# Row-scale reciprocals inside the Householder steps, and a scaled diagonal written by ScalarE

## The chip, the cores and the metric

One Trainium2 chip, all 8 cores of it, each running the same program on its own 8 of 64 graphs. The weights and the adjacency matrix are the same on every core, so each core repeats the eigen-decomposition in full. The metric is device time in microseconds (us) of the slowest core; all data are float32.

## What is computed

Four residual layers on `x` (64 graphs, 128 nodes, 128 features), each followed by a layer norm. Layer 0 is two graph convolutions followed by LSTMs over windows of 1 to 4 nodes. Layer 1 needs the eigenvectors `U` of the normalised Laplacian of the adjacency matrix, and this is where the change lies:

```python
deg = jnp.sum(A, axis=0) + jnp.sum(A, axis=1) - jnp.diagonal(A)
d_inv_sqrt = jnp.where(deg > 0, jax.lax.rsqrt(deg), 0.0)
L_norm = d_inv_sqrt[:, None] * (jnp.diag(deg) - A) * d_inv_sqrt[None, :]
_, U = jnp.linalg.eigh(L_norm)
agg = jnp.einsum('mn,bnd->bmd', U.T, features)
out = jax.nn.relu(agg @ W1 + b1) @ W2 + b2
return jnp.einsum('nm,bmd->bnd', U, out)
```

Layer 2 is a graph convolution split by the parts of the adjacency matrix, layer 3 causal attention.

## The kernel before

The work of a core has five stages. (1) The Laplacian is set up. (2) A Householder reduction of 126 steps (`NSTEP`; N is 128) makes it tridiagonal. (3) Three sweeps count the eigenvalues below 8 shifts per partition, each narrowing the interval of every eigenvalue; the elementwise products of the LSTMs are put into slots between the sweep's instructions, and PE and ACT compute the LSTM's gates beside it. (4) The eigenvectors are made and refined twice. (5) The remaining layers follow. In stages 2 to 4 one long program of VectorE (DVE) sets the order, written out by hand: every instruction raises a semaphore, and a later instruction waits for the count that it needs. `own(...)` raises a semaphore and goes on; `step(...)` (L702) raises one and waits for it before the next instruction.

**A Householder step** (L767 to L826), on every engine: DVE updates the matrices `Q` and `B` with the previous step's vector (L760, L764); ACT sums the squares of the row's tail (L292 to L296), and from step k = 63 on DVE makes the full sum itself (L781); POOL takes its square root, the norm (L418). Meanwhile DVE makes a product with `Q` (L788), a test of the pivot (L792), a product with `B` (L795), the half-turned pivot (L797), and the sign (L799). Then it needs the norm (L800 to L802):

```python
v.wait_ge(norm_done, k + 1)      # from POOL
v.wait_ge(hh_own, at_half)       # from L797, on DVE itself
at_bv = own(v.scalar_tensor_tensor(minus_bv, norm2[:, :], half_turned, sumsq[:, :], ALU.mult, ALU.subtract))
```

`inv_gam` holds, for each row, one over the row's scale; step k writes its column k + 1 (L804, or ACT at L301 in each fourth step, the rescaling ones, where k % 4 is 3). The scales themselves, `gam_rep`, are needed singly in the rescaling steps (L821 makes that one column) and as a whole after the loop.

**After the loop** (L833 to L867) DVE alone works: the reciprocal of 127 columns of `inv_gam` (L833), the diagonal `D_rep` (L835, L840, where the last entry comes from PE's last product), the off-diagonal `E_rep` (L836 to L838: all columns as products, then each fourth one overwritten by a copy), bounds on the eigenvalues (L843 to L850), and then both divided by the width of the spectrum (L852 to L862). `level_D` holds the scaled diagonal in both directions (L856, L859) and `level_n` the negated squares of the off-diagonal (L861, L862). The first sweep begins with L1035 and L940; L940 is the first reader of `level_D`. When L840 has emptied PE's result bank, PE may start on the LSTM's gates (`qt_read`). ACT waits in its own order: the copy of the transposed `Q` (L308), then a spread of `level_n` into the sweep's table (L311), then the gates (L325).

Of the kernel before, what the change touches and what calls it, by code (L numbers as in the profile page):

```python
# [16 lines left out]
ALU = mybir.AluOpType  # L17
ACT = mybir.ActivationFunctionType
# [3 lines left out]
N = 128  # L22
# [5 lines left out]
H = N // 2  # L28
# [10 lines left out]
RESCALE = 4  # L39
# [8 lines left out]
NSTEP = N - 2  # L48
WIDTH = 4.0
# [3 lines left out]
def build(nc, x, adj, Wg0, bg0, Wg1, bg1, Wih, Whh, bih, bhh, W1, b1, W2, b2, W3, b3, Wqkv, Wo, out):  # L53
# [3 lines left out]
    with ExitStack() as ctx:  # L57
        sbuf = lambda name, shape: ctx.enter_context(nc.sbuf_tensor(name, shape, F32))
        sem = lambda name: ctx.enter_context(nc.semaphore(name))
        bank = [ctx.enter_context(nc.psum_tensor(f"bank{i}", [128, 512], F32)) for i in range(8)]  # L60
# [16 lines left out]
        xrow = [sbuf(f"xrow{i}", [N, N]) for i in range(2)]  # L77
        inv_gam, gam_rep = sbuf("inv_gam", [N, N]), sbuf("gam_rep", [N, N])
# [8 lines left out]
        D_rep, E_rep, NE2 = sbuf("D_rep", [N, N]), sbuf("E_rep", [N, N]), sbuf("NE2", [N, N])  # L87
# [7 lines left out]
        level_D, level_n = sbuf("level_D", [N, 2, N]), sbuf("level_n", [N, 2, N])  # L95
# [77 lines left out]
        z2_done, root_done = sem("z2_done"), sem("root_done")  # L173
        twist_chain, sweep_chain, narrow = sem("twist_chain"), sem("sweep_chain"), sem("narrow")
        levels_set, levels_spread = sem("levels_set"), sem("levels_spread")
        cmp_ready, cmp_summed, cmp_read = sem("cmp_ready"), sem("cmp_summed"), sem("cmp_read")
        lam_in, lam_out, vec_signed, vt_ready, eig_done = (sem(n) for n in
            ("lam_in", "lam_out", "vec_signed", "vt_ready", "eig_done"))
# [81 lines left out]
        def _(act):  # L260
# [46 lines left out]
            act.wait_ge(qt_done, 1)  # L307
            act.activation(QT[:, :], bank[7][:, N:2 * N], ACT.Copy).then_inc(qt_read, 1)  # L308

            act.wait_ge(levels_set, 1)  # L310
            act.activation(G[:, PAIRS:H // 2, 0, 0, :, :], spread_n(slice(PAIRS, H // 2)), ACT.Copy).then_inc(levels_spread, 1)  # L311

# [386 lines left out]
        def _(v):  # L699
            n = [0]  # L700

            def step(ins):  # L702

                n[0] += 1
                ins.then_inc(e_vec, 1)
                v.wait_ge(e_vec, n[0])
# [44 lines left out]
            def own(ins):  # L751
                nonlocal own_count
                own_count += 1
                ins.then_inc(hh_own, 1)
                return own_count
# [11 lines left out]
            for k in range(NSTEP):  # L767
                q = k + 1
                row, nxt = xrow[k % 2], xrow[(k + 1) % 2]
                before = xrow[(k + 1) % 2][:, k:N]  # L770
                y = bank_y[k % 2][:, q:N]
                pivot, x_q = row[:, q:q + 1], row[:, q:N]
                rescale = k % RESCALE == RESCALE - 1
                gamma = gam_rep[:, k:k + 1]
                beta = beta_big if rescale else inv_gam[:, k + 1:k + 2]
                z = 2 if rescale else 1
                if k > 0:
                    at_Q = update_Q(before, k - 1)
                if q >= SUMS_ON_VECTOR:
                    v.wait_ge(x_ready, k + 1)  # L780
                    v.scalar_tensor_tensor(AU[:, q:N], x_q, 4.0, x_q, ALU.mult, ALU.mult, accum_out=sumsq4[:, :])\  # L781
                        .then_inc(sumsq_done, 1)
                if k > 0:
                    update_B(before, k - 1)
                    v.wait_ge(hh_own, at_Q)
                else:
                    v.wait_ge(x_ready, 1)
                v.scalar_tensor_tensor(zt[:, q:N], Q[:, q:N], gamma if rescale else 1.0, x_q, ALU.mult, ALU.mult,  # L788
                                       accum_out=prod[:, z:z + 1]).then_inc(w_ready, 1)
                if k > 0 and k % RESCALE == 0:  # L790
                    v.wait_ge(gamma_set, k // RESCALE)
                at_g = own(v.scalar_tensor_tensor(at_most, inv_gam[:, k:k + 1], -ZERO, pivot, ALU.mult, ALU.is_gt))  # L792
                if k > 0:
                    v.wait_ge(B_updated, k)
                own(v.scalar_tensor_tensor(dxs[:, q:N], Bm[:, q:N], 1.0, x_q, ALU.mult, ALU.mult, accum_out=prod[:, 0:1]))  # L795
                v.wait_ge(hh_own, at_g)
                at_half = own(v.scalar_tensor_tensor(half_turned, at_most, -0.5, pivot, ALU.add, ALU.mult))  # L797
                v.wait_ge(tail_and_sum_set, k + 1)
                at_signs = own(v.scalar_tensor_tensor(flipped, tail[:, :], NONE, at_most, ALU.is_le, ALU.not_equal))  # L799
                v.wait_ge(norm_done, k + 1)  # L800
                v.wait_ge(hh_own, at_half)
                at_bv = own(v.scalar_tensor_tensor(minus_bv, norm2[:, :], half_turned, sumsq[:, :], ALU.mult, ALU.subtract))  # L802
                v.wait_ge(hh_own, at_signs)
                ins = v.scalar_tensor_tensor(beta, flipped, -0.5, norm2[:, :], ALU.add, ALU.mult)  # L804
                beta_made = (beta_set, k // RESCALE + 1) if rescale else (hh_own, own_count + 1)
                if rescale:
                    ins.then_inc(beta_set, 1)
                else:
                    own(ins)
                v.wait_ge(hh_own, at_bv)  # L810
                own(v.reciprocal(minus_c, minus_bv))  # L811
                v.wait_ge(*beta_made)
                at_pivot = own(v.tensor_tensor(pivot, pivot, beta, ALU.subtract))
                v.wait_ge(y_done, k + 1)
                if rescale:
                    v.wait_ge(prod_set, k // RESCALE + 1)
                at_diff = own(v.scalar_tensor_tensor(diff, BQ[:, :, q], beta, prod[:, 0:2], ALU.mult, ALU.subtract))  # L817
                v.wait_ge(hh_own, at_pivot)
                at_step = own(v.scalar_tensor_tensor(junk_v[:, q:N], y, minus_c, x_q, ALU.mult, ALU.mult, accum_out=step_y))  # L819
                if k % RESCALE == RESCALE - 2:  # L820
                    own(v.reciprocal(gam_rep[:, k + 1:k + 2], inv_gam[:, k + 1:k + 2]))  # L821
                v.wait_ge(hh_own, at_diff)
                v.scalar_tensor_tensor(upd[:, :], diff, -1.0, minus_c.broadcast_to([N, 2]), ALU.mult, ALU.mult)\  # L823
                    .then_inc(upd_ready, 1)
                v.wait_ge(hh_own, at_step)
                v.scalar_tensor_tensor(nxt[:, q:N], x_q, step_y, y, ALU.mult, ALU.add).then_inc(x_ready, 1)  # L826
# [3 lines left out]
            v.sem_inc(q_final, 1)  # L830


            step(v.reciprocal(gam_rep[:, 0:N - 1], inv_gam[:, 0:N - 1]))  # L833
            for i in range(2):
                v.tensor_tensor(D_rep[:, i:N - 1:2], xrow[i][:, i:N - 1:2], gam_rep[:, i:N - 1:2], ALU.mult)  # L835
            v.tensor_tensor(E_rep[:, NSTEP:N - 1], gam_rep[:, NSTEP:N - 1], xrow[NSTEP % 2][:, N - 1:N], ALU.mult)  # L836
            step(v.tensor_tensor(E_rep[:, 0:NSTEP], inv_gam[:, 1:N - 1], gam_rep[:, 0:NSTEP], ALU.mult))
            step(v.tensor_copy(E_rep[:, RESCALE - 1:NSTEP:RESCALE], inv_gam[:, RESCALE:N - 1:RESCALE]))  # L838
            v.wait_ge(qt_done, 1)
            step(v.tensor_copy(D_rep[:, N - 1:N], bank[4][:, 0:1]))  # L840
            v.sem_inc(qt_read, 1)

            step(v.scalar_tensor_tensor(sizes[:, 1:N + 1], E_rep[:, :], -1.0, E_rep[:, :], ALU.mult, ALU.max))  # L843
            step(v.tensor_tensor(zup[:, :], sizes[:, 1:N + 1], sizes[:, 0:N], ALU.add))
            v.tensor_tensor(gam[:, :], D_rep[:, :], zup[:, :], ALU.subtract)
            step(v.tensor_tensor(dxs[:, :], D_rep[:, :], zup[:, :], ALU.add))
# [2 lines left out]
            step(v.scalar_tensor_tensor(es[:, 2:3], es[:, 1:2], 2e-5, es[:, 0:1], ALU.add, ALU.subtract))  # L849
            step(v.reciprocal(es[:, 17:18], es[:, 2:3]))  # L850
            by_width = es[:, 17:18]
            v.tensor_scalar(es[:, 14:15], es[:, 2:3], 1.0 / WIDTH, None, ALU.mult)  # L852
            v.tensor_scalar(es[:, 15:16], by_width, WIDTH, None, ALU.mult)

            v.tensor_scalar(E_rep[:, :], E_rep[:, :], by_width, WIDTH, ALU.mult, ALU.mult)
            v.tensor_scalar(level_D[:, 0, :], D_rep[:, :], by_width, WIDTH, ALU.mult, ALU.mult)  # L856
            step(v.tensor_scalar(es[:, 0:1], es[:, 0:1], -1e-5, by_width, ALU.add, ALU.mult))
            v.tensor_tensor(NE2[:, :], E_rep[:, :], E_rep[:, :], ALU.mult)
            v.tensor_scalar(level_D[:, 1, :], D_rep[:, ::-1], by_width, WIDTH, ALU.mult, ALU.mult)  # L859
            step(v.tensor_scalar(es[:, 0:1], es[:, 0:1], WIDTH, -FIRST_STEP, ALU.mult, ALU.add))  # L860
            v.tensor_scalar(level_n[:, 0, 1:N], NE2[:, 0:N - 1], E2_MIN, -1.0, ALU.max, ALU.mult)  # L861
            v.tensor_scalar(level_n[:, 1, :], NE2[:, ::-1], E2_MIN, -1.0, ALU.max, ALU.mult).then_inc(levels_set, 1)  # L862
# [170 lines left out]

            v.wait_ge(wt_done, 8)
            step(v.tensor_copy(G[:, 0:PAIRS, 0, 0, :, :], spread_n(slice(0, PAIRS))))  # L1035
            link = sweep(((12,), (4, 5, 11), (4, 5, 11, 12), (7, 8, 9, 10, 11, 12, 13, 14)))


# [401 lines left out]
```

## Time and profile before

| | |
|---|---|
| median of 3 runs | 475.78 us (475.71 to 475.85) |
| the profiled execution | 479.35 us; its slowest core spans 477.5 us from the first to the last instruction |
| spans of the 8 cores | 471.8 to 477.5 us |
| DVE busy | 426.2 us, 89% of the span |
| PE, ACT, POOL busy | 51%, 33%, 19% |
| stage 2, the Householder loop | 10 to 288.5 us |
| between the loop and the first sweep | 288.5 to 295.2 us |

The profile names engine, line and operation of every instruction with its start and its duration. A duration runs until the result is written; the next instruction of the same engine can start earlier. What an instruction costs its engine is therefore read from start to start where nothing is waited for, and from end to start where the next one waits for its result.

### The profile page before, as it was taken

What the parts mean: (1) busy time and instruction counts of PE and PEld (TensorE: products, weight loads), DVE (VectorE), ACT (ScalarE), POOL (GpSimd) and SP (SyncE); (2) the same over time, 40 slices, a digit from 0 to 9 for tenths busy, and PEclk for the clock granted to TensorE, in tenths of its full rate; (3) what the DMA queues carried; (4) which work ended last, traced back from release to release, by engine and by line L of the source; (5) the groups of instructions that cost most, each with busy time, mean ns of one, the idle gap of its engine ahead of it and who ended that gap; (6) DMA issues with size and microseconds to landing.
All of it is one profiled execution on the core that took longest, in us unless ns stands there. A gap on an engine that the chain in (4) does not pass through costs nothing.

```text
span 477.5 us, 6395 instructions; the slowest of 8 cores (471.8 to 477.5 us)
## 1 busy us (share of the span) xinstructions
PE 244.1 (51%) x964; PEld 191.6 (40%) x964; DVE 426.2 (89%) x3283; ACT 158.8 (33%) x725; POOL 92.0 (19%) x167
## 2 busy tenths in 40 slices
PE   3345555565544444343333326588676400579983
PEld 1234444444332333232222223367666300467973
DVE  5999999999999999999999999997999999974365
ACT  1343443343444433332323233452333300004242
POOL 5222222222222222322222220000000000103201
PEclk9999999999999999999999999596897755568887
DMA  6500000000000000000000000000000000000001
GB/s 156 143 2 1 0 2 1 1 0 1 1 1 2 1 0 1 1 1 1 2 1 1 1 1 1 0 2 0 1 1 1 1 1 1 0 1 1 1 0 44
DMA packets 5149, 4.48 MB, mean 9 GB/s; under 512 B 466, under 2 KB 4084, under 8 KB 5108
## 3 DMA queue, kind: packets, MB, share of 16 engines
q1 hardware_dynamic: 5108, 4.08, 3.2%
q14 instruction: 34, 0.28, 0.2%
q8 instruction: 7, 0.11, 0.1%
HBM read 3.56 MB, written 0.52 MB: 9 GB/s over the span
## 4 chain that ended last, share of the span: by engine, by line
DVE 64%; PE 16%; POOL 10%; issue 5%; ACT 4%; POOLq 0%; DVEq 0%; ACTq 0%
POOL norm L418 9%; DVE xrow L826 6%; DVE hc L802 5%; DVE junk_v L819 5%; DVE hc L817 4%; PE bank L569 4%; DVE BQ L760 4%; PE bank L627 3%; DVE hc L811 3%; ACT junk_a L292 3%; DVE BQ L764 2%; PE bank L576 2%; DVE zt L788 2%; DVE upd L823 2%; DVE terms L1005 2%
## 5 line engine op out<-in xcount | busy, mean ns | idle before, releaser
L536 PE MATMUL bank<-BQ,prod 128*128 128x127 f32 (+62 forms) x252 | 86.9, 442 | 154.6 <-DVE zt L788 154.6
L536 PEld LDWEIGHTS bank<-BQ,prod 128*128 128x128 f32 x252 | 63.1, 311 | 182.9 <-DVE zt L788 181.8
L418 POOL TENSOR_TENSOR norm<-sumsq,half_col 128x1 f32<-128x1 f32 x126 | 72.7, 577 | 206.9 <-ACT junk_a L292 112.1
L294 ACT ACTIVATE junk_t<-xrow 128x126 f32<-128x126 f32 (+62 forms) x126 | 31.2, 247 | 79.3 <-DVE xrow L826 79.2
L569 PE MATMUL bank<-hid,WihT 128*128 128x128 f32 (+3 forms) x144 | 43.3, 463 | 12.3 <-DVE hid L901 10.6
L292 ACT ACTIVATE junk_a<-xrow 128x127 f32<-128x127 f32 (+62 forms) x63 | 17.8, 283 | 81.0 <-DVE xrow L826 79.9
L569 PEld LDWEIGHTS bank<-hid,WihT 128*128 128x128 f32 x144 | 32.4, 241 | 20.5 <-DVE hid L901 12.1
L325 ACT ACTIVATE gates<-bank,b_col 128x128 f32<-128x128 f32 (+3 forms) x72 | 27.4, 426 | 28.0 <-PE bank L576 22.1
L802 DVE SCALAR_TENSOR_TENSOR hc<-norm,hc,sumsq 128x1 f32<-128x1 f32 x126 | 27.7, 220 | 9.6 <-POOL norm L418 0.8
L764 DVE SCALAR_TENSOR_TENSOR BQ<-xrow,upd,BQ 128x127 f32<-128x127 f32 (+62 forms) x126 | 35.4, 281 | 0.0
L826 DVE SCALAR_TENSOR_TENSOR xrow<-xrow,hc,bank 128x127 f32<-128x127 f32 (+62 forms) x126 | 35.3, 280 | 0.0
L760 DVE SCALAR_TENSOR_TENSOR BQ<-xrow,upd,BQ 128x127 f32<-128x127 f32 (+62 forms) x126 | 35.2, 280 | 0.0
L819 DVE SCALAR_TENSOR_TENSOR junk_v<-bank,hc,xrow 128x127 f32<-128x127 f32 (+62 forms) x126 | 35.0, 278 | 0.0
L795 DVE SCALAR_TENSOR_TENSOR dxs<-BQ,xrow 128x127 f32<-128x127 f32 (+62 forms) x126 | 27.5, 218 | 0.0
L296 ACT ACTIVATE sumsq<-sumsq 128x1 f32<-128x1 f32 x126 | 24.5, 195 | 0.0
L427 POOL TENSOR_TENSOR es<-es,nhalf 128x1 f32<-128x1 f32 x1 | 0.5, 548 | 119.4 <-DVE gam L1170 119.4
L294 ACT ACTIVATION_READ_ACCUMULATOR junk_t<-xrow 128x1 f32 x126 | 23.5, 186 | 0.0
L576 PE MATMUL bank<-hprev,WhhT 128*128 128x128 f32 (+2 forms) x96 | 18.9, 349 | 8.3 <-DVE hprev L901 8.3
L1005 DVE TENSOR_TENSOR terms<-wnat,polys 128x64 f32<-128x64 f32 x96 | 21.2, 221 | 1.0
L576 PEld LDWEIGHTS bank<-hprev,WhhT 128*128 128x128 f32 x96 | 16.8, 226 | 10.6 <-DVE hprev L901 10.0
L788 DVE SCALAR_TENSOR_TENSOR zt<-BQ,xrow 128x127 f32<-128x127 f32 (+47 forms) x95 | 21.0, 221 | 0.0
L811 DVE RECIPROCAL hc<-hc 128x1 f32<-128x1 f32 x126 | 20.7, 164 | 0.0
(377 smaller groups left out, 675.8 us busy)
## 6 DMA issues: line engine op xcount, KB each, us to landing
xs<-in_x SPq DMA_DIRECT2D x2, 256.0 KB, 3.9
out<-wnat SPq DMA_DIRECT2D x4, 128.0 KB, 2.1
W_sb<-in_L_gnn_W SPq DMA_DIRECT2D x1, 192.0 KB, 3.5
Wqkv_sb<-in_L_gnn_Wqkv SPq DMA_DIRECT2D x1, 192.0 KB, 3.9
Wg_sb<-in_L_gnn_Wg SPq DMA_DIRECT2D x2, 64.0 KB
W_sb<-in_L_gnn_W SPq DMA_DIRECT2D x2, 64.0 KB, 2.5
adj_sb<-in_adj SPq DMA_DIRECT2D x1, 64.0 KB, 1.7
Wo_sb<-in_L_gnn_Wo SPq DMA_DIRECT2D x1, 64.0 KB, 2.5
```

The costliest lines, as they stand in the source:

```text
L292: act.activation(junk_a[:, q:N], xrow[k % 2][:, q:N], ACT.Square, scale=2.0, accum_out=sumsq4[:, :])\
L294: act.activation(junk_t[:, q + 1:N], xrow[k % 2][:, q + 1:N], ACT.Square, accum_out=tail[:, :])
L418: pool.tensor_tensor(norm2[:, :], sumsq4[:, :], half_col[:, :], ALU.pow).then_inc(norm_done, 1)
L536: pe.matmul(bank_y[k % 2][:, q:N], prod[:, z:z + 1].broadcast_to([N, N]), BQ[:, 0, q:N], start=True, stop=True)\
L569: mm = pe.matmul(out_k[k].rearrange("p (b w) -> p b w", w=nw), WihT[:, 4 * (p - 1) + gate, :], windows(p, L, s), start=True, stop=s == 0)
L576: pe.matmul(out_k[k], WhhT[:, 4 * (p - 1) + gate, :], hprev[L][:, 0:w], start=False, stop=True).then_inc(gate_done, 1)
L760: return own(v.scalar_tensor_tensor(Q[:, k + 1:N], x_q, upd[:, 1:2], Q[:, k + 1:N], ALU.mult, ALU.add))
L764: v.scalar_tensor_tensor(Bm[:, k + 1:N], x_q, upd[:, 0:1], Bm[:, k + 1:N], ALU.mult, ALU.add)\
L802: at_bv = own(v.scalar_tensor_tensor(minus_bv, norm2[:, :], half_turned, sumsq[:, :], ALU.mult, ALU.subtract))
L811: own(v.reciprocal(minus_c, minus_bv))
L819: at_step = own(v.scalar_tensor_tensor(junk_v[:, q:N], y, minus_c, x_q, ALU.mult, ALU.mult, accum_out=step_y))
L826: v.scalar_tensor_tensor(nxt[:, q:N], x_q, step_y, y, ALU.mult, ALU.add).then_inc(x_ready, 1)
```

## The change

The reciprocals of columns 0 to 123 move into the 62 steps from k = 64 on, two columns in each, behind L799 and ahead of the wait for the norm; three columns stay after the loop. After the loop `E_rep` is written in disjoint parts (one column, two columns, 31 groups of three, and the copy of each fourth) and its magnitudes are taken before `D_rep` is made; the copy of the last diagonal entry raises `qt_read` itself and nothing waits for it. `level_D` is written by ACT from a scale that DVE hands over, and DVE waits for both halves just before the first sweep.

```diff
@@ act, ahead of the spread of level_n
+            act.wait_ge(width_set, 1)
+            act.activation(level_D[:, 0, :], D_rep[:, :], ACT.Copy, scale=es[:, 15:16]).then_inc(diagonal_set, 1)
+            act.activation(level_D[:, 1, :], D_rep[:, ::-1], ACT.Copy, scale=es[:, 15:16]).then_inc(diagonal_set, 1)
             act.wait_ge(levels_set, 1)
@@ vector, in the Householder step
                 at_signs = own(v.scalar_tensor_tensor(flipped, tail[:, :], NONE, at_most, ALU.is_le, ALU.not_equal))
+                if k >= H:
+                    done = slice(2 * (k - H), 2 * (k - H) + 2)
+                    own(v.reciprocal(gam_rep[:, done], inv_gam[:, done]))
                 v.wait_ge(norm_done, k + 1)
@@ vector, after the loop
-            step(v.reciprocal(gam_rep[:, 0:N - 1], inv_gam[:, 0:N - 1]))
+            ROWS_LEFT = 2 * (NSTEP - H)
+            step(v.reciprocal(gam_rep[:, ROWS_LEFT:N - 1], inv_gam[:, ROWS_LEFT:N - 1]))
+            groups = NSTEP // RESCALE * RESCALE
+            by_group = lambda a: a.rearrange("p (g r) -> p g r", r=RESCALE)
+            v.tensor_tensor(E_rep[:, NSTEP:N - 1], gam_rep[:, NSTEP:N - 1], xrow[NSTEP % 2][:, N - 1:N], ALU.mult)
+            v.tensor_tensor(E_rep[:, groups:NSTEP], inv_gam[:, groups + 1:NSTEP + 1], gam_rep[:, groups:NSTEP], ALU.mult)
+            v.tensor_tensor(by_group(E_rep[:, 0:groups])[:, :, 0:RESCALE - 1], by_group(inv_gam[:, 1:groups + 1])[:, :, 0:RESCALE - 1],
+                            by_group(gam_rep[:, 0:groups])[:, :, 0:RESCALE - 1], ALU.mult)
+            step(v.tensor_copy(E_rep[:, RESCALE - 1:NSTEP:RESCALE], inv_gam[:, RESCALE:N - 1:RESCALE]))
+            step(v.scalar_tensor_tensor(sizes[:, 1:N + 1], E_rep[:, :], -1.0, E_rep[:, :], ALU.mult, ALU.max))
             for i in range(2):
                 v.tensor_tensor(D_rep[:, i:N - 1:2], xrow[i][:, i:N - 1:2], gam_rep[:, i:N - 1:2], ALU.mult)
-            v.tensor_tensor(E_rep[:, NSTEP:N - 1], gam_rep[:, NSTEP:N - 1], xrow[NSTEP % 2][:, N - 1:N], ALU.mult)
-            step(v.tensor_tensor(E_rep[:, 0:NSTEP], inv_gam[:, 1:N - 1], gam_rep[:, 0:NSTEP], ALU.mult))
-            step(v.tensor_copy(E_rep[:, RESCALE - 1:NSTEP:RESCALE], inv_gam[:, RESCALE:N - 1:RESCALE]))
             v.wait_ge(qt_done, 1)
-            step(v.tensor_copy(D_rep[:, N - 1:N], bank[4][:, 0:1]))
-            v.sem_inc(qt_read, 1)
-            step(v.scalar_tensor_tensor(sizes[:, 1:N + 1], E_rep[:, :], -1.0, E_rep[:, :], ALU.mult, ALU.max))
+            v.tensor_copy(D_rep[:, N - 1:N], bank[4][:, 0:1]).then_inc(qt_read, 1)
             step(v.tensor_tensor(zup[:, :], sizes[:, 1:N + 1], sizes[:, 0:N], ALU.add))
...
             by_width = es[:, 17:18]
+            v.tensor_scalar(es[:, 15:16], by_width, WIDTH, None, ALU.mult).then_inc(width_set, 1)
             v.tensor_scalar(es[:, 14:15], es[:, 2:3], 1.0 / WIDTH, None, ALU.mult)
-            v.tensor_scalar(es[:, 15:16], by_width, WIDTH, None, ALU.mult)
             v.tensor_scalar(E_rep[:, :], E_rep[:, :], by_width, WIDTH, ALU.mult, ALU.mult)
-            v.tensor_scalar(level_D[:, 0, :], D_rep[:, :], by_width, WIDTH, ALU.mult, ALU.mult)
             step(v.tensor_scalar(es[:, 0:1], es[:, 0:1], -1e-5, by_width, ALU.add, ALU.mult))
             v.tensor_tensor(NE2[:, :], E_rep[:, :], E_rep[:, :], ALU.mult)
-            v.tensor_scalar(level_D[:, 1, :], D_rep[:, ::-1], by_width, WIDTH, ALU.mult, ALU.mult)
             step(v.tensor_scalar(es[:, 0:1], es[:, 0:1], WIDTH, -FIRST_STEP, ALU.mult, ALU.add))
...
             step(v.tensor_copy(G[:, 0:PAIRS, 0, 0, :, :], spread_n(slice(0, PAIRS))))
+            v.wait_ge(diagonal_set, 2)
             link = sweep(((12,), (4, 5, 11), (4, 5, 11, 12), (7, 8, 9, 10, 11, 12, 13, 14)))
```

## Rows read from the trace of the kernel before

**Rows 1.** The page's chain of work that ended last, shares by engine

```profile
DVE 64%; PE 16%; POOL 10%; issue 5%; ACT 4%; POOLq 0%; DVEq 0%; ACTq 0%
```

**Rows 2.** Timeline, steps 64 and 123 (start us, duration us, engine, line, operation)

```profile
160.09 0.55 POOL L418 TENSOR_TENSOR norm<-sumsq,half_col 128x1 f32<-128x1 f32 x1 [1.75 <-DVE AU L781]
160.50 0.15 DVE L797 SCALAR_TENSOR_TENSOR hc<-hc,xrow 128x1 f32<-128x1 f32 x1
160.57 0.15 DVE L799 SCALAR_TENSOR_TENSOR hc<-tail,hc 128x1 f32<-128x1 f32 x1
160.77 0.22 DVE L802 SCALAR_TENSOR_TENSOR hc<-norm,hc,sumsq 128x1 f32<-128x1 f32 x1
...
283.28 0.15 DVE L799 SCALAR_TENSOR_TENSOR hc<-tail,hc 128x1 f32<-128x1 f32 x1
283.48 0.22 DVE L802 SCALAR_TENSOR_TENSOR hc<-norm,hc,sumsq 128x1 f32<-128x1 f32 x1
```

**Rows 3.** Timeline, steps 73 and 125

```profile
180.15 0.64 POOL L418 TENSOR_TENSOR norm<-sumsq,half_col 128x1 f32<-128x1 f32 x1 [1.75 <-DVE AU L781]
180.59 0.16 DVE L799 SCALAR_TENSOR_TENSOR hc<-tail,hc 128x1 f32<-128x1 f32 x1
180.83 0.22 DVE L802 SCALAR_TENSOR_TENSOR hc<-norm,hc,sumsq 128x1 f32<-128x1 f32 x1
...
286.99 0.15 DVE L799 SCALAR_TENSOR_TENSOR hc<-tail,hc 128x1 f32<-128x1 f32 x1
287.26 0.22 DVE L802 SCALAR_TENSOR_TENSOR hc<-norm,hc,sumsq 128x1 f32<-128x1 f32 x1
```

**Rows 4.** Timeline, step 78, the reciprocal that the loop already has

```profile
192.53 0.16 DVE L821 RECIPROCAL gam_rep<-inv_gam 128x1 f32<-128x1 f32 x1
192.60 0.14 DVE L823 SCALAR_TENSOR_TENSOR upd<-hc 128x2 f32<-128x2 f32 x1
```

**Rows 5.** Timeline, from the loop's end to the bounds of the spectrum

```profile
288.54 0.95 DVE L833 RECIPROCAL gam_rep<-inv_gam 128x127 f32<-128x127 f32 x1
...
289.52 0.28 ACT L308 ACTIVATE QT<-bank 128x128 f32<-128x128 f32 x1 [2.69 <-PE bank L545]
289.52 0.36 DVE L835 TENSOR_TENSOR D_rep<-xrow,gam_rep 128x64 f32<-128x64 f32 x2
...
289.87 0.28 DVE L837 TENSOR_TENSOR E_rep<-inv_gam,gam_rep 128x126 f32<-128x126 f32 x1
290.19 0.20 DVE L838 COPY E_rep<-inv_gam 128x31 f32<-128x31 f32 x1
290.42 0.16 DVE L840 COPY D_rep<-bank 128x1 f32<-128x1 f32 x1
...
290.73 0.29 DVE L843 SCALAR_TENSOR_TENSOR cmpb<-E_rep 128x128 f32<-128x128 f32 x1 [0.15 <-DVE D_rep L840]
...
291.39 0.29 DVE L845 TENSOR_TENSOR gam<-D_rep,zup 128x128 f32<-128x128 f32 x1
```

**Rows 6.** Timeline, the division by the width and the start of the sweep

```profile
292.95 0.28 DVE L855 TENSOR_SCALAR E_rep<-E_rep,es 128x128 f32<-128x128 f32 x1
293.15 0.28 DVE L856 TENSOR_SCALAR level_D<-D_rep,es 128x128 f32<-128x128 f32 x1
293.34 0.21 DVE L857 TENSOR_SCALAR es<-es 128x1 f32<-128x1 f32 x1
...
293.58 0.29 DVE L858 TENSOR_TENSOR NE<-E_rep 128x128 f32<-128x128 f32 x1
...
294.56 0.52 ACT L311 ACTIVATE wnat<-level_n 128x384 f32<-128x384 f32 x1 [4.76 <-DVE level_n L862]
...
295.23 0.29 DVE L940 TENSOR_TENSOR wnat<-level_D,shifts 128x128 f32<-128x128 f32 x1
```

**Rows 7.** Timeline, step 90, two neighbours on DVE

```profile
217.55 0.22 DVE L802 SCALAR_TENSOR_TENSOR hc<-norm,hc,sumsq 128x1 f32<-128x1 f32 x1
217.90 0.16 DVE L804 SCALAR_TENSOR_TENSOR inv_gam<-hc,norm 128x1 f32<-128x1 f32 x1
```

More of the change, by code:

```diff
@@ L175, in build @@
         levels_set, levels_spread = sem("levels_set"), sem("levels_spread")
+        width_set, diagonal_set = sem("width_set"), sem("diagonal_set")
         cmp_ready, cmp_summed, cmp_read = sem("cmp_ready"), sem("cmp_summed"), sem("cmp_read")
```

## The prediction

> **What bounds the kernel now.** I read the chain of work that ended last first: DVE makes up 64% of it, PE 16%, POOL 10% [rows 1]. Where the change lies, in the Householder loop, behind it and in the sweeps, DVE is the engine that the others follow, so an instruction that leaves DVE's own path there is worth its time, and one put onto it costs its time unless DVE was waiting. The second view is the timeline of DVE in single steps. It answers two questions: how long DVE stands still between L799 and L802, where the reciprocals are to go, and what ends the stillness. The third is the timeline from L833 to L940, where every instruction follows the one before it.
>
> **The wait for the norm.** In step 64, L802 starts 0.20 us behind L799, though POOL's norm had ended at 160.64, 0.13 before [rows 2]. So POOL doesn't end this wait. L797 ended at 160.65, and L802 starts 0.12 behind that. The same delay is seen at L843, which starts 0.15 behind L840's end, with a semaphore operation of its own in the program between them; where a result is waited for by the instruction itself, the next starts 0.03 behind (L838 ends at 290.39, L840 starts at 290.42) [rows 5]. L802 has two waits, of which one must be handled apart, and I read the 0.20 as that: L797's end, and 0.12 until DVE's queue goes on. Of the 62 steps from 64 on, 22 are of this kind, the first at step 64 and the last at step 123, both with 0.20 [rows 2]. In the other 40, from step 73 to step 125, it is 0.24 to 0.27, and at step 73 L802 starts 0.04 behind the norm's end at 180.79 [rows 3]. There POOL decides.
>
> **The reciprocal's price.** L799 starts 0.07 behind L797 [rows 2], and L823 starts 0.07 behind the one-column reciprocal ahead of it, although that one's duration is 0.16 [rows 4]. A column more costs (0.95 - 0.16) / 126 = 0.0063 us, from the 127 columns of L833 [rows 4, 5]. So two columns should keep DVE for 0.07 + 0.01 = 0.08. The reciprocal starts 0.07 behind L799 and is out of the way at 0.15. That is 0.05 ahead of L802 in the 22 steps and some 0.10 ahead in the 40. I cost it at nothing: what hides it is the 0.12 between L797's end and L802, and POOL's norm. If that cover is gone, the price has two ends. The lower is 0, since no instruction leaves the step, so there is nothing to gain. The upper is the reciprocal in series: it starts when L799 has ended (0.15), takes 0.16 + 0.01 = 0.17, and L802 starts at 0.32 instead of 0.20 and 0.255. That is 22 x 0.12 + 40 x 0.065 = 5.2 us. I take 0, because the row that it is nearest to, a reciprocal of one column, shows 0.07 and not its duration [rows 4]. What is queued behind it on DVE is L802 and with it the step; PE's product, started by L788, doesn't wait for it, and the semaphore counts that L804 and L811 wait for are reached in any case before they could start.
>
> The Trainium skill, "VectorE: DVE Perf Modes", section "The DRAIN you can't avoid", says that the next Vector instruction can't issue until the pipe of the one before it is empty. By that rule the reciprocal would stand in series, and the time would be that of the second rival below. The starts 0.07 apart at durations of 0.15 and 0.16 speak against it here.
>
> **After the loop, up to L845.** Before, from L833 (288.54) to L845 (291.39) it takes 2.85 us [rows 5]. After, piece by piece:
> - the reciprocal of three columns, 0.16 + 2 x 0.0063 = 0.17, and 0.03 until the next starts: 0.20 (L833 takes 0.98 so);
> - products of one and of two columns, 0.07 each: 0.14;
> - the groups of three, 93 columns: the two halves of L835 and the one column of L836 take 0.35 from 289.52 to 289.87 [rows 5], so 64 columns take 0.14 and 93 about 0.17. A pattern of threes might stream worse; the bound is L837's whole duration, 0.28;
> - the copy, 0.20 + 0.03 = 0.23, and the magnitudes: L843 and L844 take 0.66 together [rows 5], so 0.33;
> - the two halves of the diagonal, 0.28, and its last column from PE's bank, between 0.07 and L840's 0.16; I take 0.08. Its product has long been there: ACT's L308, which waits for the same event, started at 289.52, and the copy comes at about 289.9;
> - the sums, 0.33.
>
> That makes 1.76, so L845 starts 1.09 earlier (0.9 to 1.1 by the bounds). What went is the long reciprocal (0.78), 33 columns fewer in a product that nobody now waits for, one wait for a result, and the operation that raised `qt_read` by itself. PE starts on the gates about 0.6 earlier, less than DVE's gain, which costs nothing as long as the first gates are ready before their slot in the sweep; and ACT, which reads those gates, had stood idle for 4.76 us ahead of L311 [rows 6].
>
> **The scaled diagonal.** L856 goes: L857 would start when L856 did, which is 0.19 [rows 6]. L859 is the same operation on as many columns and goes too: 0.20, as from L855 to L856. In sum 0.39. On ACT two activations of 128 columns come in. One costs between L308's 0.28 and L311's 0.52 for 384 columns [rows 5, 6]. The scale is written before L855 starts, so at 292.95 - 1.09 = 291.86 at the latest, and is there by 292.04; both halves are done between 292.6 and 293.1. DVE needs them at L940, now at 295.23 - 1.09 - 0.39 = 293.75. So the new wait is met 0.65 to 1.15 early, and the spread of `level_n` that is queued behind the two on ACT, released at about 293.1, loses 0.1 at most, long ahead of its reader in the second segment of the sweep. If the wait did end last, L940 and the whole sweep would stand behind it.
>
> **The sum.** 1.09 + 0.39 - 0 = 1.48 us. From L940 on nothing is changed; the later waits for gates are for chains that DVE's own products start, so they move along. The profiled execution took 479.35 us, 1.85 more than its span and 3.57 (0.75%) more than the median; 1.48 of 479.35 is 1.47 of the median. 475.78 - 1.47 = 474.3 us, 0.31% faster. A measurement of this kernel can tell about 0.2%, here 0.95 us, so below 474.83 it counts as faster and above 476.73 as slower.
>
> One thing no row prices: L804 of step 90 starts 0.13 behind L802's end without a releaser [rows 7], and 62 more instructions may move, add or remove such gaps. I allow three of them either way, 0.4.
>
> **Rivals.**
> - *The norm comes later.* The same square root takes POOL 0.55 in step 64 and 0.64 in step 73 [rows 2, 3], so what DVE does beside it can hold it. If it were held until the reciprocal's end, at 0.07 + 0.17 = 0.24 behind L799, L802 would start at 0.28 instead of 0.255 in the 40 steps: 1.0 us, which leaves 475.3, within 0.2%. For it: the two durations. Against it: in step 64 the norm ended while L799 was under way, and with the shortest duration. 13%.
> - *In series.* L802 starts only when the reciprocal has ended: 5.2 - 1.47 = 3.7 us slower, 479.5. The place is the gap between L799 and L802 in all 62 steps. It turns from gain to loss once a step loses 24 ns (1.47 / 62), and is over the bound of what can be told at 39 ns. For it: only the closeness, 0.05 us of room in 22 steps. Against it: the 0.07 of [rows 4]. With weaker forms of it, in which L802 is put off by half as much (477 us), 14%.
> - *The diagonal isn't ready, or something else starts the sweep.* ACT would have to need over 0.65 more than its dearer bound; then most of the 0.39 and some of the rest is handed back: 475.0 or so. Against it: ACT's long idleness. 5%.
>
> **How the numbers follow.** The forecast has 68%, and with its own bounds (0.2 of the tail, 0.4 of the gaps) it spans 473.9 to 474.8. The first and third rival, 18% together, lie within 0.2%; the second, 14%, is slower. The range 473.8 to 476.0 takes in the forecast and the two rivals within 0.2% and leaves out the series rival and the ends of the others, some 2 in 10.
>
> **What would show it.** In the changed profile: the two-column reciprocal starts 0.07 behind the sign operation (L799 now), and the operation that reads the norm (L802 now) still 0.20 (22 steps) or 0.24 to 0.27 behind it; norms of 0.55 to 0.64; the reciprocal of three columns with 0.17, and some 1.76 from its start to the difference that is L845 now; ACT's two scaled copies of at most 0.52 each ahead of the spread; and no idle time ahead of the first sweep. The forecast is wrong if the steps from 64 on are longer than before by over 24 ns on average, or if DVE stands idle ahead of the sweep's first instruction.

## The result and the profile after

The changed kernel takes 474.09 us in the median (473.97 to 474.32), the kernel before 475.81 beside it: a ratio of 0.9964, with a 95% interval of 0.9951 to 0.9977. That is 1.72 us less; 474.3 was forecast. On the chip of the last experiments it was 473.74 against 475.60, 0.9959 [0.9947, 0.9972].

The spans of the two profiles differ by more, 477.5 against 472.2 us, and that is not the change. Views of busy time by stretch show it, from DVE's last reduction of the eigenvectors (L1342 before) on: the stretch and its length, then busy time and instructions of PE, PE's weight loads, DVE, ACT and POOL, the granted clock of PE, the DMA share and GB/s. First the kernel before, then the changed one:

```profile
427.80:475.30 47.50, 39.94 (x258) 34.90 (x258) 25.20 (x102) 17.38 (x40) 11.09 (x10) 0.83 0.02 6
```

```profile
425.80:470.30 44.50, 35.25 (x258) 30.20 (x258) 25.11 (x102) 17.42 (x40) 11.09 (x10) 0.98 0.02 7
```

(Both stretches end some 2 us short of the last instruction; to that it is 49.8 us from L1342 on before, at a granted clock of 0.82, and 46.4 after, at 0.96.) The same 258 products take 39.94 us of PE at a granted clock of 0.83 and 35.25 at 0.98, nearly all of it at the upper of the clock's two levels, 2.4 GHz. The 0.83 lies between the levels: from 434 to 474 us the kernel before stands at 0.81. Ahead of the stage, from 400 us on, PE was busy for half of the time in both kernels, at a granted clock of 0.52 and 0.54, close to the lower level, 1.2 GHz; why one then got less than the other isn't shown. In the experiments from the loop's part to the swapped waits every kernel, the one before among them, has runs with more and with less of the clock, mostly some 3 us apart, so what is a matter of tenths is read from the stretches ahead of that stage, and a ratio stands beside it.

Ahead of that stage, L1342's counterpart starts at 425.81 instead of 427.78. Of these 1.97 us, 1.50 arise behind the loop and 0.28 in the steps from 64 on. The rest is not the change's: from the sweep's first instruction to that reduction the cores of the two profiles take anything from 130.0 to 132.6 us.

**In the steps.** The changed kernel's timeline, steps 64 and 73, against [rows 2] and [rows 3] (L422 is POOL's norm, L803 the sign, L806 the new reciprocal, L809 the reader of the norm):

```profile
160.22 0.55 POOL L422 TENSOR_TENSOR norm<-sumsq,half_col 128x1 f32<-128x1 f32 x1 [1.75 <-DVE AU L785]
160.70 0.15 DVE L803 SCALAR_TENSOR_TENSOR hc<-tail,hc 128x1 f32<-128x1 f32 x1
160.77 0.15 DVE L806 RECIPROCAL gam_rep<-inv_gam 128x2 f32<-128x2 f32 x1
160.89 0.22 DVE L809 SCALAR_TENSOR_TENSOR hc<-norm,hc,sumsq 128x1 f32<-128x1 f32 x1
...
180.26 0.64 POOL L422 TENSOR_TENSOR norm<-sumsq,half_col 128x1 f32<-128x1 f32 x1 [1.62 <-DVE AU L785]
180.70 0.15 DVE L803 SCALAR_TENSOR_TENSOR hc<-tail,hc 128x1 f32<-128x1 f32 x1
180.77 0.16 DVE L806 RECIPROCAL gam_rep<-inv_gam 128x2 f32<-128x2 f32 x1
180.94 0.22 DVE L809 SCALAR_TENSOR_TENSOR hc<-norm,hc,sumsq 128x1 f32<-128x1 f32 x1
```

The reciprocal starts 0.07 behind the sign. The reader of the norm starts 0.19 and 0.24 behind the sign, as before, and the norm takes 0.55 and 0.64, as before. Over the 22 steps the mean distance is 0.197 (0.196 before), over the 40 it is 0.254 (0.253).

**After the loop.** The changed kernel's timeline, against [rows 5] and [rows 6]:

```profile
288.39 0.18 DVE L841 RECIPROCAL gam_rep<-inv_gam 128x3 f32<-128x3 f32 x1
...
288.60 0.16 DVE L844 TENSOR_TENSOR E_rep<-gam_rep,xrow 128x1 f32<-128x1 f32 x1
...
288.75 0.25 DVE L846 TENSOR_TENSOR E_rep<-inv_gam,gam_rep 128x93 f32<-128x93 f32 x1
288.91 0.19 DVE L848 COPY E_rep<-inv_gam 128x31 f32<-128x31 f32 x1
289.14 0.29 DVE L849 SCALAR_TENSOR_TENSOR cmpb<-E_rep 128x128 f32<-128x128 f32 x1
...
289.46 0.36 DVE L851 TENSOR_TENSOR D_rep<-xrow,gam_rep 128x64 f32<-128x64 f32 x2
289.74 0.15 DVE L853 COPY D_rep<-bank 128x1 f32<-128x1 f32 x1
289.81 0.28 DVE L854 TENSOR_TENSOR zup<-cmpb 128x128 f32<-128x128 f32 x1
...
290.13 0.29 DVE L855 TENSOR_TENSOR gam<-D_rep,zup 128x128 f32<-128x128 f32 x1
...
291.69 0.28 DVE L865 TENSOR_SCALAR E_rep<-E_rep,es 128x128 f32<-128x128 f32 x1
291.75 0.40 ACT L312 ACTIVATE level_D<-D_rep,es 128x128 f32<-128x128 f32 x1 [2.11 <-DVE es L862]
...
292.06 0.39 ACT L313 ACTIVATE level_D<-D_rep,es 128x128 f32<-128x128 f32 x1
292.13 0.29 DVE L867 TENSOR_TENSOR NE<-E_rep 128x128 f32<-128x128 f32 x1
...
292.92 0.52 ACT L315 ACTIVATE wnat<-level_n 128x384 f32<-128x384 f32 x1 [0.47 <-DVE level_n L870]
...
293.58 0.29 DVE L948 TENSOR_TENSOR wnat<-level_D,shifts 128x128 f32<-128x128 f32 x1
```

From the reciprocal to the first difference (L845 before, L855 now) it takes 1.74 us instead of 2.85. From the division of `E_rep` (L855, now L865) to the sweep's first instruction it takes 1.89 instead of 2.28. ACT has both halves of the diagonal at 292.45, 1.1 us ahead of L948, and stands idle for 0.47 more before it spreads `level_n`. From the reciprocal's start to the sweep's it is 5.19 instead of 6.69.

### The profile page after: what moved, and what is told of

The parts are those of the page before. It is cut to its first block, busy times and chain, and to the rows that moved or that the text cites. A ratio compares the mean times of both kernels' runs of the same rounds, so it can differ in the third digit from the quotient of the medians.

```text
span 472.2 us, 6457 instructions; the slowest of 8 cores (469.7 to 472.2 us)
## 1 busy us (share of the span) xinstructions
PE 239.1 (51%) x964; PEld 186.1 (39%) x964; DVE 428.5 (91%) x3344; ACT 160.0 (34%) x727; POOL 92.0 (19%) x167
## 4 chain that ended last, share of the span: by engine, by line
DVE 74%; PE 11%; POOL 6%; issue 4%; ACT 4%; POOLq 0%; DVEq 0%; ACTq 0%
DVE xrow L833 6%; DVE hc L809 5%; DVE junk_v L826 5%; POOL norm L422 5%; DVE hc L824 4%; DVE BQ L764 4%; DVE BQ L768 4%; ACT junk_a L293 3%; DVE hc L818 3%; DVE zt L792 3%; PE bank L573 3%; DVE terms L1013 2%; DVE dxs L799 2%; DVE upd L830 2%; PE bank L631 2%
## 5 line engine op out<-in xcount | busy, mean ns | idle before, releaser
L540 PE MATMUL bank<-BQ,prod 128*128 128x127 f32 (+62 forms) x252 | 86.9, 442 | 154.4 <-DVE zt L792 154.4
L540 PEld LDWEIGHTS bank<-BQ,prod 128*128 128x128 f32 x252 | 63.1, 311 | 182.7 <-DVE zt L792 181.6
L422 POOL TENSOR_TENSOR norm<-sumsq,half_col 128x1 f32<-128x1 f32 x126 | 72.7, 577 | 206.7 <-ACT junk_a L293 112.2
L809 DVE SCALAR_TENSOR_TENSOR hc<-norm,hc,sumsq 128x1 f32<-128x1 f32 x126 | 27.7, 220 | 5.8 <-POOL norm L422 0.9
L799 DVE SCALAR_TENSOR_TENSOR dxs<-BQ,xrow 128x127 f32<-128x127 f32 (+62 forms) x126 | 27.6, 219 | 0.0
```

The lines of the kernel that those rows point to most:

```text
L422: pool.tensor_tensor(norm2[:, :], sumsq4[:, :], half_col[:, :], ALU.pow).then_inc(norm_done, 1)
L540: pe.matmul(bank_y[k % 2][:, q:N], prod[:, z:z + 1].broadcast_to([N, N]), BQ[:, 0, q:N], start=True, stop=True)\
```

## The experiments

Each was timed against the kernel before on the same chip. "Steps 64 to 125" is the time from the sign in step 64 to the sign in step 125 in the trace; the kernel before has 126.42 us there, the changed one 126.14 and, in its second profile, 125.91. These are the slowest cores. Over all eight it is 126.33 to 126.47 before and 125.91 to 126.15 in the two profiles of the changed kernel, so the difference of some 0.3 between the two kernels is not scatter.

**The loop's part alone.** The 62 reciprocals are added to the kernel before, and nothing is taken out.

```diff
                 at_signs = own(v.scalar_tensor_tensor(flipped, tail[:, :], NONE, at_most, ALU.is_le, ALU.not_equal))
+                if k >= H:
+                    done = slice(2 * (k - H), 2 * (k - H) + 2)
+                    own(v.reciprocal(gam_rep[:, done], inv_gam[:, done]))
```

> The kernel before with the 62 two-column reciprocals added in the steps from 64 on and nothing else; the long reciprocal after the loop stays, so the same columns are made twice. Theory (hidden in the wait, each keeps DVE 0.08 us of a stillness of 0.20 to 0.27): 475.8 us, no change, and L802's counterpart starts 0.20 or 0.24 to 0.27 behind the sign as before. Rival (in series, 5.2 us): 481. Rival (the norm is held, 1.0 us): 476.8.

Ratio 0.9994 [0.9970, 1.0018]; steps 64 to 125 took 126.12 us (125.97 to 126.16 over the cores), and the mean distance from the sign to the reader was 0.195 and 0.254. So 62 more instructions cost nothing there; the series rival and the held norm, 5.2 and 1.0 us, are out. The steps are even 0.3 shorter than before; where that comes from is said with the gaps below.

**The same work without its cover.** In the changed kernel the reciprocals stand behind the next row's update.

```diff
-                if k >= H:
-                    done = slice(2 * (k - H), 2 * (k - H) + 2)
-                    own(v.reciprocal(gam_rep[:, done], inv_gam[:, done]))
                 v.wait_ge(norm_done, k + 1)
...
                 v.scalar_tensor_tensor(nxt[:, q:N], x_q, step_y, y, ALU.mult, ALU.add).then_inc(x_ready, 1)
+                if k >= H:
+                    done = slice(2 * (k - H), 2 * (k - H) + 2)
+                    own(v.reciprocal(gam_rep[:, done], inv_gam[:, done]))
```

> The changed kernel with the same reciprocals put behind the next row's update, where DVE goes from one instruction to the next without a wait. Theory (the price is 0.07 to 0.08 us each, and only the wait for the norm hides it): 62 x 0.07 to 0.08 = 4.3 to 5.0 us slower than the changed kernel, 478.4 to 479.1. Rival (DVE has room for it anywhere in a step): 474.1.

Ratio 1.0051 [1.0026, 1.0076] against the kernel before. Steps 64 to 125 took 130.12 us, 4.0 more than in the changed kernel. The median step is 0.062 longer, a little under the 0.07 to 0.08, which is 3.8 us in the 61 steps; 0.35 more is a gap ahead of the reader in step 123. Its timeline at the end of step 64:

```profile
161.61 0.28 DVE L830 SCALAR_TENSOR_TENSOR xrow<-xrow,hc,bank 128x63 f32<-128x63 f32 x1
161.81 0.16 DVE L833 RECIPROCAL gam_rep<-inv_gam 128x2 f32<-128x2 f32 x1
161.88 0.26 DVE L764 SCALAR_TENSOR_TENSOR BQ<-xrow,upd,BQ 128x63 f32<-128x63 f32 x1
```

The reciprocal keeps DVE from 161.81 to 161.88, and nothing gives that back. The place makes the change, not the size of the operation.

**The diagonal alone.** The kernel before with ACT's two activations, and L856 and L859 left out.

```diff
+            act.wait_ge(width_set, 1)
+            act.activation(level_D[:, 0, :], D_rep[:, :], ACT.Copy, scale=es[:, 15:16]).then_inc(diagonal_set, 1)
+            act.activation(level_D[:, 1, :], D_rep[:, ::-1], ACT.Copy, scale=es[:, 15:16]).then_inc(diagonal_set, 1)
...
-            v.tensor_scalar(level_D[:, 0, :], D_rep[:, :], by_width, WIDTH, ALU.mult, ALU.mult)
-            v.tensor_scalar(level_D[:, 1, :], D_rep[:, ::-1], by_width, WIDTH, ALU.mult, ALU.mult)
...
+            v.wait_ge(diagonal_set, 2)
```

> The kernel before with the scaled diagonal alone moved to ACT. Theory: L856 and L859 leave DVE's path, 0.39 us, and the new wait is met early: 475.4 us; the sweep's first instruction starts about 0.4 earlier behind the loop's end. Rival (ACT is late with the diagonal, or the sweep's start is set by something else): 475.8 or slower.

The time can't tell: 1.0001 [0.9976, 1.0027]. The timeline can, from the division of `E_rep` to the sweep's first instruction:

```profile
292.91 0.28 DVE L859 TENSOR_SCALAR E_rep<-E_rep,es 128x128 f32<-128x128 f32 x1
...
294.80 0.29 DVE L942 TENSOR_TENSOR wnat<-level_D,shifts 128x128 f32<-128x128 f32 x1
```

1.89 us instead of the 2.28 of [rows 6]: 0.39 less, as worked out.

**The order after the loop alone.** Disjoint parts, magnitudes first, `qt_read` raised by the copy; the reciprocal of 127 columns and DVE's diagonal stay.

```diff
             step(v.reciprocal(gam_rep[:, 0:N - 1], inv_gam[:, 0:N - 1]))
...
+            step(v.scalar_tensor_tensor(sizes[:, 1:N + 1], E_rep[:, :], -1.0, E_rep[:, :], ALU.mult, ALU.max))
             for i in range(2):
...
+            v.tensor_copy(D_rep[:, N - 1:N], bank[4][:, 0:1]).then_inc(qt_read, 1)
...
```

> The kernel before with the order after the loop alone: off-diagonal in disjoint parts, magnitudes ahead of the diagonal, qt_read raised by the copy itself; the long reciprocal of 127 columns and DVE's two scaled diagonals stay. Theory: from the reciprocal's start to the first difference 0.98 + 0.14 + 0.17 + 0.23 + 0.33 + 0.28 + 0.08 + 0.33 = 2.54 instead of 2.85 us, so 0.31 less: 475.5. Rival (the parts in threes stream so badly that the order gives nothing): 475.8.

Again the time can't tell, 0.9994 [0.9967, 1.0022]; the timeline gives 2.52 us from the reciprocal to the first difference, against 2.85 before, so 0.33 for the order. The reciprocal's own share is what is left to the changed kernel's 1.74: 0.78.

```profile
288.46 0.95 DVE L833 RECIPROCAL gam_rep<-inv_gam 128x127 f32<-128x127 f32 x1
...
290.98 0.29 DVE L847 TENSOR_TENSOR gam<-D_rep,zup 128x128 f32<-128x128 f32 x1
```

**How much the wait hides.** The changed kernel with 16, 32 and 48 columns in each step's reciprocal; all but two of them are made again.

```diff
-                    done = slice(2 * (k - H), 2 * (k - H) + 2)
+                    first = max(0, 2 * (k - H) + 2 - COLUMNS)
+                    done = slice(first, first + COLUMNS)
```

(With 16 and 32 columns, `first` is 2 * (k - H) as long as the columns are there.)

> The changed kernel with 16 columns instead of 2 in each step's reciprocal (14 of them made again). Theory (DVE is kept for 0.07 + 15 x 0.0063 = 0.165 us, so the reader of the norm can't start before 0.235 behind the sign): the 22 steps that had 0.20 lose 0.04 each, the 40 with 0.24 to 0.27 nothing: 0.8 us, 474.9. Rival (in series, by full durations): 0.405 behind the sign, 10 us, 484.

> The same with 32 columns. Theory: 0.07 + 0.07 + 31 x 0.0063 = 0.335 us behind the sign; 22 x 0.135 + 40 x 0.08 = 6.2 us, 480.3. Rival (in series): 0.50 behind the sign, 16 us, 490.

Here my theory missed. With 16 columns the reader started 0.233 behind the sign in the 22 steps, as expected, but steps 64 to 125 took 126.08 us, no more than with 2 (ratio to the kernel before 0.9946 [0.9920, 0.9972]). With 32 it started 0.333 and 0.332 behind the sign, as expected, but the steps took 126.71, 0.6 to 0.8 more and not 6.2 (ratio 0.9987 [0.9968, 1.0007]). Step 64 with 32 columns shows where the rest went (L803 the sign, L813 the reader):

```profile
160.49 0.15 DVE L803 SCALAR_TENSOR_TENSOR hc<-tail,hc 128x1 f32<-128x1 f32 x1
160.56 0.34 DVE L810 RECIPROCAL gam_rep<-inv_gam 128x32 f32<-128x32 f32 x1
160.82 0.11 DVE L813 SCALAR_TENSOR_TENSOR hc<-norm,hc,sumsq 128x1 f32<-128x1 f32 x1
160.86 0.14 DVE L815 SCALAR_TENSOR_TENSOR inv_gam<-hc,norm 128x1 f32<-128x1 f32 x1
```

The reader is shown with 0.11 instead of 0.22, and the next instruction follows it by 0.04 instead of 0.14. In the mean its duration fell to 0.118 in the 22 steps and to 0.140 in the 40. So up to 0.1 of it passes while the reciprocal still runs, and what counts is its end. In the 22 steps it ends 0.450 behind the sign, against 0.416 in the changed kernel; in the 40 it ends at 0.473, against 0.474. That gives 22 x 0.034 = 0.75 us and nothing in the 40, which is what was seen. With 16 columns the same holds: the reader's duration is 0.184 in the 22 steps, and it ends at 0.416, where it had ended with 2. To test this new reading, 48 columns:

> The changed kernel with 48 columns in each step's reciprocal (46 of them made again). With 32 columns the reader of the norm started at 0.332 us behind the sign in all steps, as worked out, but its duration fell from 0.220 to 0.131, and the steps hardly grew. Theory (its first 0.09 passes while the reciprocal still runs, so what counts is where it ends): it starts at 0.07 + 0.07 + 47 x 0.0063 = 0.436 and ends at 0.567, against 0.417 in 22 steps and 0.474 in 40 now: 22 x 0.15 + 40 x 0.093 = 7.0 us, 481.1. Rival (the wait hides a reciprocal of any length): 474.1.

479.69 us against 475.60, ratio 1.0086 [1.0072, 1.0099]; steps 64 to 125 took 131.79 us, 5.6 to 5.9 more than the changed kernel's two profiles. Step 73:

```profile
181.54 0.14 DVE L803 SCALAR_TENSOR_TENSOR hc<-tail,hc 128x1 f32<-128x1 f32 x1
181.61 0.44 DVE L808 RECIPROCAL gam_rep<-inv_gam 128x48 f32<-128x48 f32 x1
181.97 0.11 DVE L811 SCALAR_TENSOR_TENSOR hc<-norm,hc,sumsq 128x1 f32<-128x1 f32 x1
182.01 0.14 DVE L813 SCALAR_TENSOR_TENSOR inv_gam<-hc,norm 128x1 f32<-128x1 f32 x1
```

The reader ends at 0.432 + 0.119 = 0.551 in the mean, so 22 x 0.135 + 40 x 0.078 = 6.1 us. The 7.0 expected had put its duration at 0.131; the 6.1 is more than was seen by some 0.3, and as much had gone into gaps in steps 66 and 83 of the changed kernel (told of below), which aren't there in this run. So the size is right and the cover is finite. At 0.0063 per column the ends give room for an estimated 27 columns in the 22 steps (48 - 0.135 / 0.0063) and 36 in the 40 (48 - 0.078 / 0.0063). The starts alone would have given 10 and 19.

**What ends the wait.** Two edits, both in the steps from 64 on. In one the pivot's test stands ahead of the update of `B` and of the product with `Q`, and the half-turned pivot ahead of the product with `B`:

```diff
...
+                if early:
...
+                    at_g = own(v.scalar_tensor_tensor(at_most, inv_gam[:, k:k + 1], -ZERO, pivot, ALU.mult, ALU.is_gt))
                 if k > 0:
                     update_B(before, k - 1)
...
+                if early:
+                    v.wait_ge(hh_own, at_g)
+                    at_half = own(v.scalar_tensor_tensor(half_turned, at_most, -0.5, pivot, ALU.add, ALU.mult))
                 own(v.scalar_tensor_tensor(dxs[:, q:N], Bm[:, q:N], 1.0, x_q, ALU.mult, ALU.mult, accum_out=prod[:, 0:1]))
```

> The changed kernel with the pivot's test and the half-turned pivot (L792 and L797 of before) made ahead of the products with B and Q in the steps from 64 on; the number of instructions is the same. Theory (in 22 steps the wait ends 0.12 behind the half-turned pivot's end, and would now end with the norm or the reciprocal): about 0.05 us less in ten steps and 0.025 in twelve, 0.8 us, 473.3; the reader of the norm starts 0.15 behind the sign in step 64. Rival (something else, such as the sign's own end, sets the 0.20): 474.1, still 0.20.

Ratio to the kernel before 0.9937 [0.9917, 0.9958]; steps 64 to 125 took 125.59 us, 0.3 to 0.55 less than in the changed kernel. Step 64 (L805 the half-turned pivot, L813 the sign, L819 the reader, L540 PE's product, L834 its reader):

```profile
160.07 0.59 POOL L422 TENSOR_TENSOR norm<-sumsq,half_col 128x1 f32<-128x1 f32 x1 [1.75 <-DVE AU L786]
...
160.32 0.15 DVE L805 SCALAR_TENSOR_TENSOR hc<-hc,xrow 128x1 f32<-128x1 f32 x1
...
160.46 0.69 PE L540 MATMUL bank<-BQ,prod 128*128 128x63 f32 x2 [1.61 <-DVE zt L797]
...
160.53 0.16 DVE L813 SCALAR_TENSOR_TENSOR hc<-tail,hc 128x1 f32<-128x1 f32 x1
160.61 0.16 DVE L816 RECIPROCAL gam_rep<-inv_gam 128x2 f32<-128x2 f32 x1
160.70 0.22 DVE L819 SCALAR_TENSOR_TENSOR hc<-norm,hc,sumsq 128x1 f32<-128x1 f32 x1
...
161.04 0.15 DVE L830 TENSOR_TENSOR xrow<-xrow,inv_gam 128x1 f32<-128x1 f32 x1
161.19 0.22 DVE L834 SCALAR_TENSOR_TENSOR hc<-BQ,inv_gam,prod 128x2 f32<-128x2 f32 x1
```

The reader starts 0.17 behind the sign instead of 0.19, now 0.04 behind the norm's end at 160.66; in the mean of the 22 steps it is 0.179, and 0.038 behind the norm. So the 0.20 was the half-turned pivot's and went with it.

But the 22 steps themselves didn't get shorter, as the 0.8 expected had it: from sign to sign they took 0.1 us more in sum than in the changed kernel's first profile, and the other 40 took 0.7 less. The edit also puts the test ahead of the product with `Q`, which starts PE's product. The product with `Q` comes 0.07 later in the step, PE's product with it, and in step 64 that one now holds the step: L834 starts 0.04 behind the product's end (160.46 + 0.69) and 0.15 behind L830. In the changed kernel its counterpart followed at the usual 0.07:

```profile
161.22 0.15 DVE L820 TENSOR_TENSOR xrow<-xrow,inv_gam 128x1 f32<-128x1 f32 x1
161.29 0.21 DVE L824 SCALAR_TENSOR_TENSOR hc<-BQ,inv_gam,prod 128x2 f32<-128x2 f32 x1
```

It is so up to step 103 in the 22 and up to step 90 in the 40. The norm changed too, from 0.548 to 0.575 in the 22 steps and from 0.591 to 0.563 in the 40, with other instructions of DVE beside it; that they are the cause was not isolated. Nearly 0.6 of the 0.7 was gained in steps of the 40 from 92 on, where PE doesn't hold the step.

In the other edit only the two waits change places, so that the norm's is the one that is handled apart:

```diff
-                v.wait_ge(norm_done, k + 1)
-                v.wait_ge(hh_own, at_half)
+                for waited in ((norm_done, k + 1), (hh_own, at_half))[::-1 if k >= H else 1]:
+                    v.wait_ge(*waited)
```

> The changed kernel with the two waits ahead of the reader of the norm in the other order in the steps from 64 on, so that the wait for the norm is the one that is handled apart. Theory (what is handled apart goes on 0.12 us behind its event, the other 0.04): the 40 steps that end with the norm lose 0.08 each, the others little: 3.2 to 3.8 us, 477.3 to 477.9. Rival (the order of the two waits is of no account): 474.1.

Ratio 1.0042 [1.0019, 1.0064]; steps 64 to 125 took 129.71 us, 3.6 to 3.8 more. Step 73:

```profile
180.17 0.64 POOL L422 TENSOR_TENSOR norm<-sumsq,half_col 128x1 f32<-128x1 f32 x1 [1.63 <-DVE AU L785]
...
180.60 0.15 DVE L803 SCALAR_TENSOR_TENSOR hc<-tail,hc 128x1 f32<-128x1 f32 x1
180.67 0.16 DVE L806 RECIPROCAL gam_rep<-inv_gam 128x2 f32<-128x2 f32 x1
180.92 0.22 DVE L809 SCALAR_TENSOR_TENSOR hc<-norm,hc,sumsq 128x1 f32<-128x1 f32 x1
```

The norm ends at 180.81 and its reader starts 0.11 later, where it was 0.04. In the mean of the 40 steps it is 0.114 against 0.035. What is handled apart also has a record of its own in the trace, in the changed kernel at the line of the second wait:

```profile
L808 DVEq EVENT_SEMAPHORE  x126: 21/21/21, 11.0 to 287.0; - x126
```

It starts 0.039 behind the half-turned pivot's end, in the 22 steps as in the 40, and in the 22 the reader follows it by 0.076; together that is the 0.115. With the waits swapped it starts 0.038 behind the norm's end in the 40 steps, and the reader again follows by 0.076.

**The two together, and more in the wait.** The early half-turned pivot, and besides the off-diagonal's product of the two columns before in each step from 65 on. The copy of each fourth column goes into the last step, and short products stay after the loop.

```diff
...
                     own(v.reciprocal(gam_rep[:, done], inv_gam[:, done]))
+                    if k > H:
+                        made = slice(done.start - 2, done.stop - 2)
+                        own(v.tensor_tensor(E_rep[:, made], inv_gam[:, made.start + 1:made.stop + 1], gam_rep[:, made], ALU.mult))
...
```

> The kernel with the half-turned pivot made early, and besides in each step from 65 on the off-diagonal's product of the two columns before, behind the reciprocal, and in the last step the copy of each fourth column; after the loop three short products and one column's copy stay. Theory (the wait still hides 0.07 more, since the reader's first 0.09 may pass under it): 0.55 less than the changed kernel from the half-turned pivot and 0.15 less after the loop, 473.4. Rival (the wait is full, 61 x 0.07): 477.8.

473.40 us, ratio 0.9954 [0.9941, 0.9968]. Steps 64 to 125 took 125.85 us, 0.3 more than with the early pivot alone. It lies in two steps, 66 and 115, which are longer by 0.15 and 0.23 on all cores; the median step is as long as it was, so the 61 products themselves cost nothing that shows. From the reciprocal to the first difference it took 1.59 instead of 1.74. The changed kernel beside it:

> The changed kernel again, on the chip of the two above: 474.1 us; loop, wait and tail as in its first profile. A rival would be that its gain over the kernel before was of the first chip alone: 475.8.

473.74 us, ratio 0.9959 [0.9947, 0.9972]. So both are faster than the kernel before, and between themselves the 0.34 us can't be told. In the steps 0.55 less was expected. Over the cores they took 125.80 to 125.88, against 125.91 to 126.03 in this second profile of the changed kernel and 125.93 to 126.15 in the first, so 0.1 to 0.2 less.

## Why the prediction was right

- *The sum.* After the loop 1.48 us was forecast and 1.50 measured, the same on all eight cores; by parts: the reciprocal 0.78 and 0.78; the order 0.31 and 0.33; the diagonal 0.39 and 0.39. The bounds for the groups of three weren't needed: 93 columns took 0.16 until the next instruction started.
- *Nothing for the loop.* Shown by the reciprocals alone (steps 64 to 125 not longer, ratio 0.9994) and by the price without cover, 0.062 each. The step of the prediction that was too narrow is the room: it was put at 0.05 us in the 22 steps, from starts alone. It is some 0.10 more, since the reader's first part passes under the reciprocal. The number forecast didn't hang on it, but the 14% of the series rival did: the closeness was all that spoke for it.
- *What ends the wait.* The reading of the 0.20 as the half-turned pivot's end and the delay of a wait that is handled apart was right: moving the pivot took it away, and swapping the waits put the delay onto the norm. That the 22 steps would be shorter without it, as was expected later, was not right, since PE's product then ends them.
- *The gaps without a releaser*, allowed for at 0.4 either way. They are at fixed places: the kernel before, the diagonal alone and the order alone have them in steps 72, 78, 84 and 90 (some 0.6 us in sum over the usual distances), on all eight cores. The changed kernel in both of its profiles, the loop's part alone and the one with 16 columns have them in steps 66 and 83 instead (some 0.3). In step 90 the 0.35 of [rows 7] is now 0.14:

```profile
217.56 0.22 DVE L809 SCALAR_TENSOR_TENSOR hc<-norm,hc,sumsq 128x1 f32<-128x1 f32 x1
217.70 0.15 DVE L811 SCALAR_TENSOR_TENSOR inv_gam<-hc,norm 128x1 f32<-128x1 f32 x1
```

So these 0.3 came with the reciprocals and not with the rest of the change, and they fit the 0.25 us by which 1.72 measured exceeds 1.47. That they fell out in its favour is luck: the prediction allowed for them either way and had no sign for them. What makes the gaps was not tried, and the 1.72 has an interval of 1.1 to 2.3 us, so the total alone doesn't show this last quarter.

- *The rule of the Trainium skill.* The runs don't show it here: the instruction behind the uncovered reciprocal starts at 161.88, 0.07 behind it, while its duration runs to 161.97. The Trainium skill, "VectorE: DVE Perf Modes", section "The DRAIN you can't avoid", has the next Vector instruction wait until the pipe is empty, but adds that one that isn't held starts earlier. The same page of the Trainium skill, section "Two Vector instructions with no wait between them", counts one as held where its operands start in another group of 32 partitions than those before it; here every operand spans all 128 partitions, so the exception fits the 0.07. The prediction had quoted the rule without it.

## What to carry to other kernels

A short piece of work is free where its engine stands still for a wait that ends later anyway, and costs about its start-to-start time where the engine goes on without one: the same 62 instructions cost nothing in one place and some 3.8 us in the other. Measure the room to the end of the instruction that waits, not to its start, and look which of two waits ends it before you fill it. Where an instruction has two waits, the one that comes later should not be the one that is handled apart. And when an instruction is moved ahead of another, look what that other one starts: here it was PE's product, which then held the step.

## What the runs showed of the hardware

An instruction of one column that reads a scalar per partition was shown with 0.220 us where DVE had stood still ahead of it, and with 0.117 to 0.140 behind a reciprocal of 32 or 48 columns; up to 0.1 us of what the profile calls its duration runs beside the instruction ahead. Of two waits in front of one instruction, the second in the program was the slow one, at 0.114 us behind its event against 0.035. Gaps of 0.08 to 0.35 us without a releaser stand in the same steps on all eight cores and move when instructions are added. And the last stage, with the same products, took 46.4 us to the last instruction where the granted clock was 0.96 or 49.8 where it was 0.82, a difference larger than the whole change.
